# A graph network kernel: the turned slot lists are made at another place of the vector engine's step, in three buffers

## The diff under test

`turn_pair` gets a third buffer for its output, is called for unit u + 2 in place of u + 1, and stands first in the vector engine's step rather than between `score_pair` and `scores`.

```diff
-        turned_hot = [carve(region, taken, [8 * P], f16) for _ in range(2)]
+        turned_hot = [carve(region, taken, [8 * P], f16) for _ in range(3)]
...
             def turn_pair(u):
                 dve.wait_ge(slots_loaded[u % 3], 16 * (u // 3 + 1))
-                if u >= 2:
-                    dve.wait_ge(rows_psum, 2 * (u - 1))
+                if u >= 3:
+                    dve.wait_ge(rows_psum, 2 * (u - 2))
                 for a in range(2):
-                    z = nc.vector.tensor_scalar(turned_hot[u % 2][:, a * 4 * P:(a + 1) * 4 * P],
+                    z = nc.vector.tensor_scalar(turned_hot[u % 3][:, a * 4 * P:(a + 1) * 4 * P],
...
             def attend(s, b, first):
                 u = s - LEAD
+                if 0 <= u + 2 < TOTAL:
+                    turn_pair(u + 2)
                 if b is not None and b >= 1:
                     split_weights(b - 1)
...
                     score_pair(u - 1)
-                if 0 <= u + 1 < TOTAL:
-                    turn_pair(u + 1)
                 if b is not None:
                     scores(b // BPS, b // BPS % 2, b % BPS)
```

More of the change, by code:

```diff
@@ L1824, in fetch_pair @@
                     to = bank[5][:, i * P:(i + 1) * P]
-                    here = turned_hot[u % 2][:, i * P:(i + 1) * P]
+                    here = turned_hot[u % 3][:, i * P:(i + 1) * P]
                     nc.tensor.matmul(to, here, p_table[:, h, 0:D], start=True, stop=False)
                     nc.tensor.matmul(to, here, p_table[:, h, D:2 * D], start=False, stop=False)
-                    z = nc.tensor.matmul(to, turned_hot[u % 2][:, (4 + i) * P:(5 + i) * P],
+                    z = nc.tensor.matmul(to, turned_hot[u % 3][:, (4 + i) * P:(5 + i) * P],
                                          q_pair[at % 2][:, i % 2, :], start=False, stop=True)
@@ L1835, in fetch_pair @@
                         z = nc.tensor.matmul(bank[3 + a][:, t * 2 * D:(t + 1) * 2 * D],
-                                             turned_hot[u % 2][:, (2 * a + t) * P:(2 * a + t + 1) * P],
+                                             turned_hot[u % 3][:, (2 * a + t) * P:(2 * a + t + 1) * P],
                                              y_table[:, source_block(u, a), :], start=True, stop=True)
```

## The program it belongs to

```python
edge_feat = jnp.concatenate([x[src], x[tgt]], axis=1)
h = jax.nn.relu(edge_feat @ W1 + b1)
w = jax.nn.sigmoid(h @ W2 + b2)[:, 0]
agg = jax.ops.segment_sum(w[:, None] * x[src], tgt, num_segments=x.shape[0])
attended = x + agg
...
x = _layernorm(x + out, axis=-1)
```

## The kernel as it stood

| what | before |
|---|---|
| median of 3 runs | 1416.89 us |
| the three runs | 1411.33, 1416.89, 1423.91 us |
| the profiled execution's own time | 1421.88 us |
| its span | 1420.1 us |
| TensorE busy, share of the span | 72% |
| vector engine busy | 69% |
| ScalarE busy | 47% |
| GpSimd busy | 46% |
| granted TensorE clock, mean | 0.817 of full |

### One profiled run, no edit

One profiled execution on the slowest core, in us unless ns is written; L12 is line 12 of the kernel. 1 busy time (PEld: TensorE's weight loads), 2 busy tenths in 40 slices (PEclk: granted clock), 3 DMA queues, 4 the chain that ended last, 5 costly groups with the idle time before them and its releaser, 6 DMA issues.

```text
span 1420.1 us, 32758 instructions
## 1 busy us (share of the span) xinstructions
PE 1027.5 (72%) x9885; PEld 788.3 (56%) x9886; DVE 981.8 (69%) x3477; ACT 673.5 (47%) x2508; POOL 656.0 (46%) x789
## 2 busy tenths in 40 slices
PE   4767665998998999237766767777777777777870
PEld 3656564777787877125544545454555555454550
DVE  7988887899998886136566656655665665566567
ACT  6555555211000222026655656555655666565666
POOL 1000001366743676755555555545556565555502
PEclk8999999899999999557688778778767677777685
DMA  3000000000000111444454454535445454444401
GB/s 81 1 0 0 0 0 1 1 3 3 2 3 4 38 43 51 142 118 140 132 148 142 134 150 143 147 116 156 134 135 157 141 146 144 138 131 147 138 28 47
DMA packets 77263, 120.07 MB, mean 85 GB/s; under 512 B 20488, under 2 KB 39484, under 8 KB 77116
## 3 DMA queue, kind: packets, MB, share of 16 engines
q0 software_dynamic: 22272, 60.85, 15.1%
q1 hardware_dynamic: 54844, 57.44, 13.5%
HBM read 111.41 MB, written 6.81 MB: 83 GB/s over the span
## 4 chain that ended last, share of the span: by engine, by line
DVE 37%; PE 27%; issue 15%; another core or an unknown queue 13%; ACT 6%; DVEq 1%; POOL 1%; ACTq 0%; POOLq 0%
PE bank L1748 6%; DVE t L1346 6%; DVE stage L997 4%; DVE region L1412 4%; PE bank L1633 4%; DVE region L1396 3%; PE bank L1835 2%; PE bank L1635 2%; ACT PQ L2104 2%; DVE region L1428 2%; PE bank L1848 2%; PE bank L1787 2%; PE bank L1709 2%; PE bank L1783 2%
## 5 line engine op out<-in xcount | busy, mean ns | idle before, releaser
L891 POOL DMA_INDIRECT region<-src_split,region x464 | 445.5, 960 | 331.4 <-remote 113.7
L1346 DVE SCALAR_TENSOR_TENSOR t<-bank,vec 128x128 f32<-128x128 f32 x464 | 107.0, 287 | 199.0 <-remote 157.1
L1748 PE MATMUL bank<-U,region 128*128 128x256 f16 (+1 forms) x1875 | 236.6, 276 | 3.8 <-DVE U L1137 2.1
L1826 PE MATMUL bank<-xs,region 128*128 128x128 f16 x572 | 132.0, 252 | 123.1 <-DVE region L1412 68.2
L1748 PEld LDWEIGHTS bank<-U,region 128*128 128x128 fp8e4 x1875 | 179.4, 99 | 36.3 <-DVE U L1137 2.8
L2104 ACT ACTIVATE PQ<-region 128x128 f32<-128x128 f32 x572 | 169.7, 300 | 62.1 <-issue 35.8
L2093 ACT CAST region<-bank 128x512 f16<-128x512 f32 x286 | 153.4, 579 | 92.8 <-remote 47.7
L1988 ACT CAST region<-bank 128x500 f32 x202 | 119.7, 593 | 92.2 <-PE bank L1635 68.2
L1848 PE MATMUL bank<-region 128*128 128x256 f16 x572 | 126.7, 352 | 30.5 <-issue 27.0
L1828 PE MATMUL bank<-region 128*128 128x128 f16 x572 | 136.2, 258 | 11.9 <-issue 11.9
L1827 PE MATMUL bank<-xs,region 128*128 128x128 f16 x572 | 135.3, 257 | 10.6 <-issue 10.6
(11 more groups left out here) (272 smaller groups left out, 2367.0 us busy)
## 6 DMA issues: line engine op xcount, KB each, us to landing
region<-slot_rows SPq DMA_DIRECT2D x143, 256.0 KB
region<-src_split,region POOLq DMA_INDIRECT x464
region<-in_dst_dram SPq DMA_DIRECT2D x116, 64.0 KB
region<-tgt_split SPq DMA_DIRECT2D x116, 16.0 KB
src_split<-U SPq DMA_DIRECT2D x25, 64.0 KB, 1.5
src_split<-xs SPq DMA_DIRECT2D x25, 64.0 KB, 1.5
tgt_split<-q SPq DMA_DIRECT2D x25, 64.0 KB, 1.6
slot_rows<-aggT SPq DMA_DIRECT2D x88, 3.2 KB
```

The lines of the kernel that those rows point to most:

```text
L891: nc.gpsimd.indirect_dma_start(out=G[:, p * TPS + i, :], out_offset=None, in_=src_split, in_offset=bass.IndirectOffsetOnAxis(ap=listed[n % ...
L1346: z = nc.vector.scalar_tensor_tensor(out=spare[i][:, :], in0=bank[q % 2][:, i * P:(i + 1) * P], scalar=0.0, in1=vec[:, W2, :], op0=ALU.max ...
L1748: z = nc.tensor.matmul(bank[2 * (k % 2) + p][:, 0:width], count[:, h, b * P:(b + 1) * P], U[k % 2][:, h, 0:width], start=h == 0, stop=h == ...
L1826: nc.tensor.matmul(to, here, p_table[:, h, 0:D], start=True, stop=False)
```

## Timing with the edit

New time over old: 1.0146, so slower.

The changed kernel took 1441.43 us in the median (1434.31 to 1445.52, 10 runs), the kernel before 1418.64 us beside it (1411.33 to 1426.09, 10 runs). The ratio is 1.0146, with a 95% interval of 1.0116 to 1.0175: about +21 us by the ratio, +22.8 us by the medians. Every ratio here is taken from the fast runs and is not exactly the quotient of two medians. In the profiled executions nearly all of the loss lies in the attention stage: their spans differ by 26.8 us (1420.1 and 1446.9 us), and from the first pair score to the last one passed 1372.8 - 623.4 = 749.4 us before and 1399.5 - 625.9 = 773.6 us after, 24.2 us more. A lower clock is not the cause: the mean granted clock was 0.817 before and 0.829 after.

What follows compares the result with a forecast made beforehand. The prediction took TensorE to bound the attention stage. About +23 us for delayed pair scores and about -14 us at the batch scores summed to about +10 us, so 1427 us, range 1394 to 1460 us.

Steps and rivals of the forecast that it cites:

- TensorE bounds the stage and waits for the pair score: Attention stage: TensorE idles before a pair's fetch, 63.4 us in 34 waits for the vector engine's previous pair score.
- the turning was nearly free at its old place and is not at the head: Vector engine: 0.62 us a step leaves a place waiting anyway in 84 of 107 steps, goes ahead of the pair score.
- the delay of the pair score: Vector engine's pair score: 0.27 us of turning left unhidden, in 87 steps where TensorE waited, about +23 us.
- given back at the batch scores: Vector engine's batch scores: in 23 steps where they did not wait, 0.62 us each comes back, about -14 us.
- the 87 waits: TensorE before the fetch: 34 waits for the pair score and 53 put down to nothing, used for the +23 us.
- no idle except in front of the fetch: TensorE in the attention stage: goes from pair to pair, idle only before a pair's fetch, 63.4 and 53.4 us.
- That condition ... may hold up everything behind it.: Turning's wait for fetched rows: 1.6 us so far, now met about 2 us earlier in the step; no loss priced.
- the second unit of lead buys nothing: Turning for unit u + 2: no gain from the longer lead, as TensorE never waited for a turned list.

## Review

### Why the prediction was right, and where its sum was short

The forecast was slower, by about 10 us, 1427 us in all, with a range of 1394 to 1460 us. The measured time is 1441.4 us, slower by 22.8 us (about 21 us by the ratio). The direction was right, and the forecast loss was about half of the measured one. It was also no firm forecast: slower by over 1% had a chance of 0.39. Point by point:

- **TensorE bounds the stage and waits for the pair score; the turning was nearly free at its old place and is not at the head.** This held. With the turning alone moved to the head, its wait for rows already met, the kernel took 1427.6 us, 0.63% or 8.9 us over the kernel before (interval 0.33 to 0.94%). The forecast had worked out +23 us for the delay of the pair score and -14 us given back at the batch scores, so +9 to +10 us. The agreement is partly luck: the two terms were not measured one by one, and the 87 waits in the +23 us include 53 that the profile puts down to nothing. With a lead of two, three buffers and the turning at its old place the kernel took 1413.7 us (ratio 0.9964): without the head there is no loss.
- **TensorE has "no idle except in front of the fetch".** This was misread: in the kernel before it had 62.6 us more at four places inside and behind the fetch. With the change these fell by 46.3 us while the idle time in front of the fetch grew by 73.8 us.
- **"That condition ... may hold up everything behind it."** The wait for the fetched rows did grow: the idle time before the turning went from 7 to 208 us, and at least 189 us of it were waits for these rows. But this wait alone, put at the head of the kernel before, cost nothing that could be measured (1416.8 us, ratio 1.0005), since idle time further down fell in exchange. With a fourth buffer in the changed kernel, which takes this wait away, the time was 1425.9 us (ratio 1.0032). So the wait costs only together with what else stands at the head, and its length in the list wasn't its price.
- **"TensorE never waited for a turned list, so the second unit of lead buys nothing."** The premise is true, and here is the step that failed: the lead was priced at nothing. At the head, behind the wait for rows, it costs. With the same wait and the same work at the head but a lead of one the kernel took 1423.9 us, 0.35% over the kernel before, in place of 1.46%. A part of it lies at the turning's input. SyncE starts the slot lists in one program order with the windows of target rows, which wait for TensorE's batch scores; with a lead of two units, the list behind a window is needed a step sooner, and the shortest time from its start to its turning fell from 7.0 to 2.6 us. With only the list put before the window on SyncE, the changed kernel went from 1.46% to 0.49% slower (1421.8 us), which is 13.8 us by the ratios, while the same exchange in the kernel before gave nothing (1414.4 us, ratio 0.9997). This is the term that was missing from the sum: 13.8 of about 21 us. The other 7 us, left with timely lists, lie near the forecast's 10.

So the main cause of the loss is the place: the turning, moved to the head of the step, is work on the way to the pair score that TensorE waits for, and there TensorE's waits for that score doubled, from 63.4 to 131.4 us. How much this costs depends on what else meets at that place: the end of the fetch, and the lead of two with its lists started behind the windows. Taking any one away gives back most of the 1.46%: a fourth buffer for the wait leaves 0.32%, a lead of one 0.35%, the list before the window 0.49%, and the old place none (ratio 0.9964). Each of them alone gives back 13.8 us or more, so the costs don't add up like parts.

Why the lists matter that much is open. In the changed kernel only 5 turnings between 650 and 1370 us waited for a list, 7.1 us in all; the waits that shrank when the lists were started earlier were those for the fetched rows. And with lists as late in a kernel with wait and turning at the head and a lead of one, the turnings waited 16.4 us for lists, but only about 5 us were lost (ratio 1.0071 against 1.0035, with overlapping intervals).

### What to carry to other kernels

Work that moves up ahead of something a bound engine waits for has to be priced with its inputs, not only with its own time: for each wait that it brings, ask when it is met at the new place, and follow a transfer's start back through the queue of the engine that issues it, to whatever stands before it in program order. One more buffer together with one more unit of lead leaves the reuse condition where it was; to loosen the condition, add the buffer and keep the lead. And a long wait in the list isn't yet a loss: test it by putting the wait alone into the kernel before.

### What the runs showed that I had not expected

- 126.8 us of waiting for the fetched rows on the vector engine, put at the head of its step in the kernel before, left the time unchanged (1416.8 us, ratio 1.0005), in a kernel in which TensorE waits for that engine.
- With a lead of one, the turning and the wait for rows at the head gave 1423.9 us with the wait first and 1417.2 us with the work first (ratios 1.0035 and 0.9992). Work that runs before a wait may be hidden in it, but the intervals overlap, and this isn't shown.
- Modelled ends of matmuls lay over 2 us before the moment at which both readers of their results started (908.62 against 910.96 and 911.07 us), and all 35 "remote" waits before the turning after the change (119.3 us) ended with TensorE's own count of the fetched rows, 1.6 to 6.8 us behind the modelled end. So TensorE's idle time in the list can be shorter than its records make it look, and "remote" at this line was TensorE of this core.
